# Attention scores of two row groups in alternation: one double unit in place of two units

## The edit

The function `scores(p, u)` now issues two units, u and u + 1, whose heads lie in neighbouring groups of 32 rows. For each half and each of the three products it issues one matmul of the first group into bank S[0] and then one of the second group into bank S[1]. Both units are signalled as before, each by its last matmul. The double unit waits for row maximum u - 1, where a single unit u waited for u - 2. The calls for units 1, 3, 5 and 7 go; those for 0, 2, 4 and 6 stay where they were and do the work of two. The order of the other engines stays as it was.

```diff
--- before.py
+++ after.py
@@ -382,17 +382,18 @@
             def scores(p, u):
 
                 s, g = divmod(u, 4)
-                rows = slice(32 * g, 32 * g + 32)
-                bank = S[u % 2]
                 if u == 0:
                     pe.wait_ge(q_split, 2 * p + 2)
                     pe.wait_ge(k_split, p + 1)
-                wait(pe, max_ready, 8 * p + u - 1)
+                wait(pe, max_ready, 8 * p + u)
                 for a in range(KC):
                     for n, (l, r) in enumerate(((q_hi, k_hi), (q_lo, k_hi), (q_hi, k_lo))):
-                        last = mm(bank[:, a * 256:(a + 1) * 256], l[rows, a, s, :],
-                                  r[rows, a, s, :, :], start=n == 0, stop=n == 2)
-                last.then_inc(s_done, 1)
+                        for d in range(2):
+                            rows = slice(32 * (g + d), 32 * (g + d) + 32)
+                            last = mm(S[d][:, a * 256:(a + 1) * 256], l[rows, a, s, :],
+                                      r[rows, a, s, :, :], start=n == 0, stop=n == 2)
+                            if a == KC - 1 and n == 2:
+                                last.then_inc(s_done, 1)
 
             def transposed_exp(p, u):
                 pe.wait_ge(exp_ready, 8 * p + u + 1)
@@ -545,7 +546,7 @@
                 if on[4]:
                     expert_unit(p4, 7)
                 if on[2]:
-                    scores(p2, 1)
+                    pass
                 if on[3]:
                     pe.wait_ge(oTl_ready, p3 + 1)
                     output_projection(p3)
@@ -559,7 +560,6 @@
                     transpose_context(p1)
                 if on[2]:
                     transposed_exp(p2, 0)
-                    scores(p2, 3)
                     scores(p2, 4)
                 if on[1]:
                     pe.wait_ge(cTl_ready, p1 + 1)
@@ -575,7 +575,6 @@
                     pe.wait_ge(k32_ready, p1 + 1)
                     transpose_xn(p1)
                 if on[2]:
-                    scores(p2, 5)
                     transposed_exp(p2, 2)
                     times_v(p2, 1)
                     scores(p2, 6)
@@ -583,7 +582,6 @@
                     pe.wait_ge(xTl_ready, p1 + 1)
                     queries(p1)
                 if on[2]:
-                    scores(p2, 7)
                     transposed_exp(p2, 3)
                 if on[3]:
                     turn((y_ready, p4 + 1))
```

## What the kernel has to compute

```python
q = split(jnp.einsum('btc,oc->bto', query, wq) + bq) * SCALE      # 16 heads of 16
k = split(jnp.einsum('btc,oc->bto', key, wk) + bk)
v = split(jnp.einsum('btc,oc->bto', value, wv) + bv)
...
scores = jnp.einsum('bhnrd,bhncd->bhnrc', qb, kc)
scores = jnp.where(valid[None, None], scores.astype(jnp.float32), neg_inf)
attn = jax.nn.softmax(scores, axis=-1)
out = jnp.einsum('bhnrc,bhncd->bhnrd', attn, vc)
...
x = x + jnp.tanh(g_xattn[0]) * attention(layernorm(x), ctx_1024, ctx_1024)
x = x + jnp.tanh(g_ffn[0]) * experts(layernorm(x))
```

## Where the time went without the edit

| what | value |
|---|---|
| time, median of 3 runs (lowest to highest) | 1315.94 us (1314.87 to 1318.73) |
| span of the profiled execution | 1320.4 us |
| TensorE matmuls (PE) | 1240.8 us busy, 94% of the span |
| TensorE weight loads (PEld) | 1057.5 us busy, 80% |
| VectorE (DVE) | 1037.2 us busy, 79% |
| ScalarE (ACT) | 922.8 us busy, 70% |
| GpSimd (POOL) | 588.0 us busy, 45% |
| share of the chain of waits: PE, "issue", DVE | 82%, 8%, 6% |
| share of that chain: score matmuls (L393) | 15% |
| mean granted TensorE clock | 0.945 of full |

### Its profile

The page is one execution under the profiler, slowest core; times in us unless marked ns, Lnnn a source line. Parts: engine busy times, 40 slices in busy tenths (PEclk is TensorE's granted clock), DMA queues, the critical chain, the costliest instruction groups (busy, mean ns, idle before and its releaser), DMA issues.

```text
span 1320.4 us, 31753 instructions
## 1 busy us (share of the span) xinstructions
PE 1240.8 (94%) x9176; PEld 1057.5 (80%) x9270; DVE 1037.2 (79%) x3994; ACT 922.8 (70%) x2192; POOL 588.0 (45%) x968
## 2 busy tenths in 40 slices
PE   4899999999999999999999999999999999999986
PEld 3788888888888888888888887888888888888874
DVE  3668778878888878888878888778887888788773
ACT  3677667777777777777678777677776677767653
POOL 4544345544444545445444444454543454444410
PEclk9789899989999989999999999899998999899897
DMA  5100100100000000100110000000010001010000
GB/s 152 38 25 17 33 16 32 32 16 32 32 16 32 32 32 16 32 32 16 32 32 29 18 32 26 22 32 32 16 32 19 28 32 32 16 32 17 9 9 16
DMA packets 39789, 37.78 MB, mean 29 GB/s; under 512 B 3257, under 2 KB 39761, under 8 KB 39761
## 3 DMA queue, kind: packets, MB, share of 16 engines
q1 hardware_dynamic: 39760, 37.43, 9.0%
HBM read 29.02 MB, written 8.39 MB: 28 GB/s over the span
## 4 chain that ended last, share of the span: by engine, by line
PE 82%; issue 8%; DVE 6%; ACT 1%; DVEq 1%; POOL 1%; DMA 0%; SPq 0%; POOLq 0%; ACTq 0%
PE bank L439 22%; PE bank L393 15%; PE bank L379 11%; PE bank L401 10%; PE bank L370 9%; PE bank L361 6%; PE bank L421 2%; PE bank L435 2%; PE bank L503 2%; DVE mix L918 2%; PE bank L422 2%; DVE oT_lo L818 2%; DVE o_sum L897 1%; PE bank L510 1%; DMA w_nat<-in_L_ffn_combine_w_dram 0%
## 5 line engine op out<-in xcount | busy, mean ns | idle before, releaser
L642 ACT ACTIVATE e_q<-neg_s,neg_max 128x128 f32<-128x128 f32 x1024 | 322.3, 393 | 29.3 <-DVE neg_max L873 29.3
L918 DVE SCALAR_TENSOR_TENSOR mix<-act_e,w_tok,mix 128x256 f32<-128x256 f32 x448 | 266.2, 651 | 6.0 <-ACT act_e L659 6.0
L873 DVE CUSTOM_DVE_ANT_0 neg_s<-bank,cst 128x128 f32<-128x128 f32 x1024 | 232.6, 283 | 25.5 <-ACT e_q L642 18.6
L439 PE MATMUL bank<-ew_hi,x2T_hi 128*128 128x512 f32 x512 | 251.3, 491 | 0.0
L880 DVE TENSOR_TENSOR e_lo<-bank,e_hi 128x512 f16<-128x512 f32 x256 | 175.9, 687 | 86.1 <-ACT e_hi L649 84.8
L649 ACT ACTIVATE e_hi<-bank 128x512 f16<-128x512 f32 x256 | 152.6, 596 | 107.6 <-PE bank L401 107.5
L659 ACT ACTIVATE act_e<-bank 128x512 f32<-128x512 f32 x256 | 152.1, 595 | 80.0 <-PE bank L439 79.1
L439 PE MATMUL bank<-ew_hi,x2T_lo 128*128 128x512 f32 x512 | 203.2, 397 | 0.0
L439 PE MATMUL bank<-ew_lo,x2T_hi 128*128 128x512 f32 x512 | 202.2, 395 | 0.0
L393 PE MATMUL bank<-k_hi,q_hi 32*128 32x256 f32 x512 | 170.8, 349 | 2.3 <-POOL q_lo L1133 1.5
L1077 POOL TENSOR_SCALAR k_round<-k 128x512 fp32r<-128x512 f32 x32 | 19.9, 623 | 334.5 <-ACT k L705 334.5
(11 more groups left out here) (139 smaller groups left out, 2835.4 us busy)
## 6 DMA issues: line engine op xcount, KB each, us to landing
x_in<-in_x_dram SPq DMA_DIRECT2D x32, 256.0 KB, 2.7
c_in<-in_ctx_dram SPq DMA_DIRECT2D x32, 256.0 KB, 2.9
x_res<-in_x_dram SPq DMA_DIRECT2D x32, 256.0 KB, 2.9
out_dram<-y SPq DMA_DIRECT2D x32, 256.0 KB, 2.1
w_nat<-in_L_ffn_expert_w_dram SPq DMA_DIRECT2D x8, 256.0 KB, 5.1
w_nat<-in_L_xattn_wq_dram SPq DMA_DIRECT2D x1, 256.0 KB, 5.1
w_nat<-in_L_xattn_wk_dram SPq DMA_DIRECT2D x1, 256.0 KB, 5.4
w_nat<-in_L_xattn_wv_dram SPq DMA_DIRECT2D x1, 256.0 KB, 5.6
```

The lines of the kernel that those rows point to most:

```text
L439: last = mm(bank[:, :], l, r, start=False, stop=n == len(terms) - 1)
L642: last = nc.scalar.activation(e_q[:, u % 4, j, :], neg_s[:, u % 2, j, :], ACT.Exp, bias=neg_max[:, u, j:j + 1], scale=-1.0)
L873: last = v.tensor_tensor_reduce(neg_s[:, u % 2, j, :], S[u % 2][:, j * P:(j + 1) * P], causal, -1.0, 3.4e38, ALU.add, ALU.min, accum_out=n ...
L918: ins = v.scalar_tensor_tensor(out=mix[:, s, :], in0=term, scalar=w, in1=mix[:, s, :], op0=ALU.mult, op1=ALU.add)
```

## On the chip

Slower: a run takes 20.4% more time than it did.

| | before | after |
|---|---|---|
| time, median of 4 runs (lowest to highest) | 1317.34 us (1314.87 to 1331.8) | 1583.57 us (1580.78 to 1584.8) |
| ratio after to before, 95% interval | | 1.2042, 1.1995 to 1.2089 |
| span of the profiled execution | 1320.4 us | 1582.5 us |
| mean granted TensorE clock | 0.945 | 0.838 |

The change makes the kernel 266 us slower, twice what was forecast (134 us). The page of after: busy time of TensorE, the granted clock in 40 slices (tenths of full speed), and the chain of waits by engine.

The account below looks back on a forecast made before the run. TensorE was taken as the bound (busy 94% of the span, 82% of the chain of waits). From 1316 us, waits of 6.8 less overlap of 2.5 us a step, over 32 steps, add some 138 us: 1450 us, range 1385 to 1515.

Parts of the forecast that it names:

- The waits: TensorE ahead of double units 2+3, 4+5 and 6+7: waits of 1.7, 3.0 and 2.1 us, 6.8 us a step.
- The gain of the overlap: TensorE's score matmuls: a double unit costs about one single unit; at most 3.6 us a step saved, 2.5 us counted.
- The net at full clock: TensorE's order, each step: waits of 6.8 us less 2.5 us of overlap, 4.3 us; over 32 steps some 138 us slower.
- The step that failed: TensorE's clock, lowered by idle time, against shrinking later waits for VectorE and ScalarE: left against each other, no size given.
- The strongest way to the other side: Slack later in the step takes up the waits, overlap pays 2.5 us a step: 1236 us; faster was given 0.05.

## Looking back

### Why the prediction had the direction right and half the size

The prediction said: slower by 134 us, 1450 us, since each double unit must wait for two row maxima where a single unit waited for one two units back. The time was 1583.57 us, 266 us slower and outside its range of 1385 to 1515 us. The mechanism was right; one term was set to nothing that is nearly half of the outcome.

**Main cause of the outcome.** VectorE reads both score banks, and the double unit needs both back. That puts three round trips into every step (TensorE, then VectorE or ScalarE and VectorE, then TensorE), 222.4 us of idle TensorE over the run or about 7 us a step, against an overlap that saves a little over 2 us. These waits less the gain cost 156 us. This was measured with the waits of both kernels filled by small matmuls whose results nobody reads, and so with the clock near full in both (means 0.982 and 0.977): after took 1443.75 us and before 1288.03 us. On top of that, TensorE's granted clock falls to half behind the waits, and the work there takes 1.7 to 1.8 times as long (a double unit 1.65 us in place of 0.97, the projection of the keys 2.86 in place of 1.62). This costs 140 us in the changed kernel (1583.57 to 1443.75 when its waits are filled) and 25 us in the one before (1313.42 to 1288.03), so the change adds 114 us by it. 156 + 114 = 270 us is the distance from 1313.42 to 1583.57; it splits that one difference in two and is no check of it. Beside the earlier runs of before (1317.34) it is 266 us.

**The waits.** The forecast took 1.7, 3.0 and 2.1 us a step for the double units 2+3, 4+5 and 6+7 from the moments at which row maxima 1, 3 and 5 ended before. Measured: 2.11, 2.99 and 2.21 us in one step, 7.3 in place of 6.8 us, and 7.0 on average. These sizes were right. The 1.7 us was read in one of the slow steps of before; read in the same way in the step ahead of it, at full clock, the three are 2.11, 3.10 and 2.07 us. With row maximum 1 moved ahead of the residual in VectorE's order, and nothing else changed, the kernel took 1510.91 us in place of 1583.57 and the first wait was gone, so it was that order that made it, as the prediction said.

**The gain of the overlap.** Forecast: a double unit costs one single unit, and 2.5 us a step come off TensorE's path. Measured at full clock: 0.97 us a double unit, and 0.91 us where only units 6 and 7 were paired, at a place without a wait (1284.10 us, with 1313.42 for before). With the waits filled the four double units take 0.91 + 3 x 0.98 = 3.85 us, where the path of before had 5 x 0.90 + 1.49 = 5.99 us (unit 1 lay in another wait): 2.14 us a step, slightly less than forecast. The Trainium skill ("TensorE: Matmul & The Clock Gate", Part 3, on packing small matmuls) says that matmuls of different row groups run at the same time in the array; the trace agrees, with twelve matmuls in the time of six. The Trainium skill ("TensorEngine Tiling (Array Packing)", Gotcha 1: PSUM Pressure) says that different row tiles write to different PSUM banks and that this adds pressure on PSUM. Here the double unit takes both score banks and leaves none for the next one, and the waits follow. No run gave the kernel more banks, so how much of the loss they would take away is not shown.

**The net at full clock.** 6.8 - 2.5 = 4.3 us a step, 138 us, was forecast; 43.0 - 38.1 = 4.9 us a step and 156 us were measured with the waits filled. This part of the sum held.

**The step that failed.** "More idle time may lower the granted clock in more steps; later waits for VectorE and ScalarE may shrink, so I leave the two against each other." The clock was named and then priced at nothing; it measured 114 us. The trace of before had the price: a step of 42.3 us at a mean clock of 0.88 beside steps of 38.1 us at 1.00, with one wait of 1.4 us in each. The very rows from which the waits were read lie in such a step: the first matmul of unit 2 at 656.69 took 0.58 us and that of unit 6 at 670.27, at full clock again, 0.38 us. Only 3 of 17 steps were of that kind; with four waits of 2.1 to 3.0 us every step is, and a step pays 47.7 - 43.0 = 4.7 us. The other side did not come where before had its one regular wait: the wait for the attention's low half, ahead of the output projection, grew from 1.37 to 2.26 us, since unit 1 had filled 0.9 us of it. Two terms of unlike size were cancelled without rows for either. With 114 us for the clock the forecast would have been about 1565 us.

**The strongest way to the other side**, that slack later in the step would take up the waits (1236 us), did not occur: TensorE's order is fixed, and what stands behind a waiting double unit can't pass it. With the clock near full in both kernels the changed one still took 43.0 us a step in place of 38.1.

### What to carry to other kernels

Before pairing matmuls of two row groups into two banks, look at what a pair does to the distance between the writer and the reader of each bank: with two banks, pairing turns double buffering into single buffering. Pair where the trace shows both banks already read. One pair so placed took 2.4% off the time, while four pairs, three of them behind a row maximum that had only just ended, cost 20%. And when a change puts idle time on TensorE, price the clock as a term of its own: take the same work from stretches of the trace at either level of the granted clock, and allow for its fall in every step that gets longer waits, as happened here. Look first whether the rows that you read lie at the full or the low clock.

### What the runs showed of the hardware

The clock fell behind waits of a few microseconds with work between them: in after, a wait of 2.26 us, 1.7 us of matmuls, a wait of 2.11 us; the double unit behind it still took 0.97 us, and from 748.6 to 756.0 us the granted clock was 0.50, through the end of the next wait and the 5.3 us of gapless matmuls behind it. With the waits filled by small matmuls whose results nobody reads, the clock stayed at 1.00 in the step shown, with 0.6 to 0.9 us of idle time left in each wait. The Trainium skill ("TensorE: Matmul & The Clock Gate", Part 1, What's actually happening) says that the throttled clock is the default and that activity releases it; the filled waits agree. Filling also paid in the kernel before, where 18 such matmuls a step took 2.1% off the time (1.8 to 2.4%).

Two units issued one after the other also overlap in part: with the alternation undone, twelve matmuls took 1.32 us at full clock, not 2 x 0.90. In the timeline the first matmul of the second unit starts beside the third of the first (654.42 and 654.41). What lets it do so was not looked into.
